# GpSimd raises a quarter of the adjacency chunks to the power -1

## The edit

For chunks 3, 7, 11 and 15 of each block, GpSimd copies the chunk to its `inv` buffer with 1e-18 added and then raises it to the power -1, in place; ScalarE makes logarithm and exponential for the other twelve only. The waits are recounted to match. The semaphores `powered` and `guarded` and a column `minus1` are new.

```diff
+POWERED = (3, 7, 11, 15)
+LOGGED = tuple(c for c in range(MCH) if c not in POWERED)
...
+            nc.gpsimd.memset(s["minus1"][:], -1.0)
...
         @block.gpsimd
         def _(pool):
 
+            def power(ub, c):
+                n, v = width(c), inv[c % NINV]
+                hold(pool, adj_in[c % MBUF], (16 * MCH // MBUF) * ub + 16 * (c // MBUF + 1), held)
+                hold(pool, weighted, MCH * ub + (c + 1), held)
+                nc.gpsimd.tensor_scalar(v[:, 0:n], adj[:, c % MBUF, 0:n], s["tiny"][:, 0:1], None, ALU.add).then_inc(guarded, 1)
+                hold(pool, guarded, len(POWERED) * ub + (POWERED.index(c) + 1), held)
+                nc.gpsimd.tensor_tensor(v[:, 0:n], v[:, 0:n], s["minus1"][:, 0:1].to_broadcast([P, n]), ALU.pow).then_inc(powered, 1)
+
             pool.dma_start(x_in[:], x_dram[:, 0:UB]).then_inc(x_loaded, 16)
+            for c in POWERED:
+                power(0, c)
             with pool.Fori(0, NUB - 1) as b:
                 hold(pool, x_made, b + 2, held)
                 pool.dma_start(x_in[:], x_dram[:, bass.ds((b + 1) * UB, UB)]).then_inc(x_loaded, 16)
+                for c in POWERED:
+                    power(b + 1, c)
                 hold(pool, out_made, b + 2, held)
                 pool.dma_start(out[:, bass.ds(b * UB, UB)], x_out[:]).then_inc(out_stored, 16)
                 hold(pool, out_stored, 16 * b + 16, out_left)
...
 
             def invert(ub, c):
                 n, v = width(c), inv[c % NINV]
-                act.wait_ge(logged, MCH * ub + (c + 1))
+                act.wait_ge(logged, len(LOGGED) * ub + (LOGGED.index(c) + 1))
                 nc.scalar.activation(v[:, 0:n], v[:, 0:n], ACT.Exp, scale=-1.0).then_inc(inverted, 1)
 
             def raise_(ub, c):
             def chunks(ub, b, last):
                 for c in range(MCH):
                     then = (ub, c + AHEAD) if c < MCH - AHEAD else None if last else (ub + 1, c + AHEAD - MCH)
-                    if then:
+                    if then and then[1] in LOGGED:
                         log(*then)
                     raise_(ub, c)
-                    if then:
+                    if then and then[1] in LOGGED:
                         invert(*then)
                     if b is not None:
                         piece(b, c)
             def square(ub, c):
 
                 n, v = width(c), inv[c % NINV]
-                dve.wait_ge(inverted, MCH * ub + (c + 1))
+                if c in POWERED:
+                    dve.wait_ge(powered, len(POWERED) * ub + (POWERED.index(c) + 1))
+                else:
+                    dve.wait_ge(inverted, len(LOGGED) * ub + (LOGGED.index(c) + 1))
                 nc.vector.scalar_tensor_tensor(out=v[:, 0:n], in0=v[:, 0:n], scalar=-2.0, in1=v[:, 0:n],
                                                op0=ALU.add, op1=ALU.mult).then_inc(squared, 1)
 
```

More of the change, by code:

```diff
@@ L1545, in second_half @@
         logged, inverted, raised, weighted = sem("m_logged"), sem("m_inverted"), sem("m_raised"), sem("m_weighted")
-        squared = sem("m_squared")
+        squared, powered = sem("m_squared"), sem("m_powered")
+        guarded = sem("m_guarded")
         x_made = sem("m_x_made")
@@ L1896, in layer_kernel @@
             "sign": sb("sign", [P, LOGP]), "eps": sb("eps", [P, 1]),
-            "tiny": sb("tiny", [P, 1]), "minus2": sb("minus2", [P, 1]),
+            "tiny": sb("tiny", [P, 1]), "minus2": sb("minus2", [P, 1]), "minus1": sb("minus1", [P, 1]),
             "chunks": sb("chunks", [P, 1], I32), "row_first": sb("row_first", [P, 1], I32),
```

## The program it belongs to

```python
def sensitivity(r, mu, sigma):                 # mu = 1.0, sigma = 0.5
    return jnp.exp(-(1.0 / r - 1.0 / mu) ** 2 / (2.0 * sigma * sigma))
msg = z @ W + B                                # z: the layer-normalised x
sens = sensitivity(dist_matrix, MU, SIGMA)
weights = jnp.where(dist_matrix < CUTOFF, sens, 0.0)     # CUTOFF = 1.0
x = x + weights @ msg
```

## Baseline

| What | Value |
| --- | --- |
| time, median of 2 | 6400.27 us |
| span of the profiled execution | 6394.6 us |
| busy over the span: TensorE, VectorE, ScalarE, GpSimd | 70%, 61%, 46%, 20% |
| weighing pass, L1843 | 320 times, mean 2726 ns |
| granted TensorE clock, 4000 to 6000 us | 0.92 |

### Its profile

How to read it: one execution, slowest core, us unless ns; L and a number is a source line. 1 busy time by engine, 2 the same in 40 slices (tenths; PEclk the granted TensorE clock), 3 DMA queues, 4 the chain that set the end, 5 groups by cost and what they waited for, 6 DMA issues and landing times. The chain is left out here.

```text
span 6394.6 us, 40968 instructions
## 1 busy us (share of the span) xinstructions
PE 4505.6 (70%) x12075; PEld 2102.7 (33%) x12075; DVE 3917.9 (61%) x3433; ACT 2957.4 (46%) x2085; POOL 1266.5 (20%) x1254
## 2 busy tenths in 40 slices
PE   7873987799992141111129968889988898889888
PEld 3431444444441021111104333333333333333333
DVE  4698778890000117555523367878778777878785
ACT  5000111100000020000013379999999999999995
POOL 0100000006677428777520000000000000000000
PEclk7786998899996555555569989999999999999999
DMA  2793665568880101111013244444444444444441
GB/s 82 321 429 145 250 228 200 202 264 341 303 303 24 65 11 20 17 21 21 19 32 81 59 166 163 163 162 159 155 164 162 160 154 157 170 153 162 159 162 37
DMA packets 151728, 966.86 MB, mean 151 GB/s; under 512 B 43116, under 2 KB 70114, under 8 KB 80242
## 3 DMA queue, kind: packets, MB, share of 16 engines
q1 hardware_dynamic: 96870, 871.94, 37.7%
q0 software_dynamic: 47024, 83.10, 4.2%
q10 hardware_dynamic: 7776, 11.10, 0.5%
HBM read 879.10 MB, written 86.90 MB: 151 GB/s over the span
## 5 line engine op out<-in xcount | busy, mean ns | idle before, releaser
L1672 PE MATMUL m_acc<-m_adj,m_msg 128*128 128x500 f32 x3160 | 1540.5, 640 | 339.8 <-DVE m_adj L1843 337.7
L429 PE MATMUL f_acc<-f_adj,h_items 128*128 128x500 f32 x3160 | 1334.4, 583 | 36.7 <-DMA f_b_user<-b_user 18.3
L1843 DVE SCALAR_TENSOR_TENSOR m_adj<-m_adj,y 128x2500 f32<-128x2500 f32 x320 | 872.4, 2726 | 265.2 <-ACT y L1744 263.6
L1672 PEld LDWEIGHTS m_acc<-m_adj,m_msg 128*128 128x128 f32 x3160 | 641.7, 209 | 1195.0 <-issue 774.9
L1836 DVE SCALAR_TENSOR_TENSOR y<-y 128x2500 f32<-128x2500 f32 x320 | 871.7, 2724 | 16.8 <-ACT y L1739 8.0
L429 PEld LDWEIGHTS f_acc<-f_adj,h_items 128*128 128x128 f32 x3160 | 598.2, 190 | 761.2 <-issue 727.8
L1734 ACT ACTIVATE y<-m_adj,tiny 128x2500 f32<-128x2500 f32 x320 | 748.8, 2340 | 0.7
L1744 ACT ACTIVATE y<-y,minus 128x2500 f32<-128x2500 f32 x320 | 747.8, 2337 | 1.3 <-DVE y L1836 1.3
L1739 ACT ACTIVATE y<-y 128x2500 f32<-128x2500 f32 x320 | 718.4, 2245 | 0.1
L530 DVE TENSOR_TENSOR keys<-keys 128x1024 f32<-128x1024 f32 (+1 forms) x346 | 548.0, 1584 | 269.1 <-ACT keys L499 113.0
L932 POOL DMA_INDIRECT a_got<-d_table,a_index x512 | 605.8, 1183 | 161.2 <-issue 155.7
(11 more groups left out here) (312 smaller groups left out, 3837.9 us busy)
## 6 DMA issues: line engine op xcount, KB each, us to landing
m_adj<-adj_t SPq DMA_DIRECT2D x300, 1250.0 KB, 5.3
f_adj<-adj_t SPq DMA_DIRECT2D x180, 2000.0 KB
d_sums<-f_blank POOLq DMA_DIRECT2D x48, 1056.0 KB, 167.7
f_adj<-adj_t SPq DMA_DIRECT2D x20, 1750.0 KB
e_spread<-d_gates SPq DMA_DIRECT2D x80, 250.0 KB, 5.4
m_adj<-adj_t SPq DMA_DIRECT2D x20, 1000.0 KB, 4.7
d_end_id<-f_place,f_target POOLq DMA_INDIRECT x512
a_got<-d_table,a_index POOLq DMA_INDIRECT x512, 2.4
```

The lines of the kernel that those rows point to most:

```text
L429: ins = nc.tensor.matmul(acc[:, 0:UB], s["h"][:, c * CT + k, :], adj[:, c % NBUF, k * UB:(k + 1) * UB], start=(c == 0 and k == 0), stop=False)
L1672: ins = nc.tensor.matmul(acc[:, 0:UB], msg[:, c * MT + k, :], adj[:, c % MBUF, k * UB:(k + 1) * UB], start=(c == 0 and k == 0), stop=(c * ...
L1843: nc.vector.scalar_tensor_tensor(out=r, in0=r, scalar=1.0, in1=v[:, 0:n], op0=ALU.is_lt, op1=ALU.mult).then_inc(weighted, 1)
```

## Measured

Slower: a run takes 464.9% more time than it did.

The kernel after takes 36134.36 us (median of 2 runs, 36132.44 to 36136.28) against 6400.27 us: 5.649 times as long, 95% interval 5.638 to 5.660. The profiled execution has a span of 36134.7 us.

What follows compares the result with a forecast made beforehand. ScalarE was taken to bound the pass before, GpSimd's loop after: 37 + 7.9 us, 45 to 46 a chunk, a block of 183 instead of 129.7 us, 53 x 20 = 1070 us more, 7470 us; range 6150 to 9300.

Steps and rivals of the forecast that it cites:

- The price of the power: GpSimd, chunks 3, 7, 11, 15: some sixteen fill-like passes, 35 us a power, about 37 us with the guarded copy.
- The loop: Second pass: four powers chained with square, last exponential and weighing, T + 7.9 us each; hidden up to T about 24.
- the way back: From GpSimd's power to the weighing that frees its buffer: square 2.76, last exponential 2.36, weighing about 2.7, together 7.9 us.
- VectorE held by GpSimd's reads: Second pass: VectorE's two-operand square and weighing cannot run beside GpSimd's reading; end 8830 us, chance one in three.
- The rival's own sum: Second pass, a block: VectorE's 103 us and 4 x 37 of GpSimd add up to 251 us; chance one in three.
- ScalarE bounds the pass: Second pass: ScalarE, busy 483 of 500 us, sets the pace, TensorE close behind; at most about 15 us a block to gain.
- The sign: Whole kernel: slower 0.68, within 2% 0.08, faster by over 2% 0.24.
- 24 us by the prediction's loop: Second pass: GpSimd's copy and power hide up to about 24 us together; beyond, each microsecond costs four per block.

## Afterwards

### Why the prediction was wrong: a power that costs eleven times the estimate

The main cause of the result is the price of the power on GpSimd: 397.7 us for one chunk with every other engine at rest, 159 ns for each element of a partition. The 80 powers take 30360 us in the kernel after, and the kernel grew by 29734 us, from 6400 to 36134.

- **The price of the power failed.** No row had it, and the prediction took sixteen times GpSimd's plain fill, 35 us, as a judgement. The measured power is 182 fills (397.7 against 2.18 us). A sum with the same operands takes 4.35 us, so the price lies in the operation and not in its form; it is the same for elements of 1e-18 and for elements from 1 up, and a tenth of the elements costs a tenth (40.2 us). This one term put the time outside the range. The range was drawn around a guess as if the guess had an upper bound; the only bound the rows gave was the lower one, 2.2 us.
- **The loop was the right mechanism, with a second term too small.** The power of a chunk waits for the weighing of the chunk four before, and its result goes through VectorE and ScalarE back to that weighing; so GpSimd's work counts in full once it is long. But the way back was taken as 7.9 us (square, exponential, weighing). With fills of 46.5 us in GpSimd's place, which hold up nobody, it measured 14.8 us a turn: VectorE's fixed order puts the weighing of the chunk before and the square of the next one in between, and the end of a block adds to it. With both terms as measured the loop gives the kernel after: 1518 us of powers, 39 of copies and 4 x 14.8 are 1616 us, the block's length. (A slip of the prediction is small beside this: four turns of 37 us for copy and power and 7.9 us for the way back are 180 us, and it went on with 183, 60 us over the pass.)
- **VectorE held by GpSimd's reads was the rival, at one in three, and it is there.** A weighing of 2.76 us stood for 328.7 us under one power. With fills of 46.5 us instead, no square and no weighing was longer than 2.77 us. The Trainium skill (SBUF — State Buffer, "Who interferes with whom") states that a VectorE instruction with two SBUF inputs contends with a GpSimd instruction that reads SBUF, not with one that only writes it; the traces agree in both halves. But the hold isn't the cause of the result. GpSimd is 86% of the chain, and its gap behind a power, 13.3 us, is the 13.2 us behind the fills; what contention adds is about 5 us a chunk (copies of 9.5 for 6.6 us, powers of 399.7 for 397.7), some 400 us in all. Its price shows where GpSimd's work is short: with a sum in place of the power the kernel took 6923 us, and with five fills of the same length 6375 us, so the reads cost 548 us. The rival's own sum, VectorE's 103 us and GpSimd's time one after the other, would be 103 + 4 x 404.3 = 1720 us a block at the measured power and copy. The block is 1616: the last chunk's power is 80 us shorter, and the gaps between GpSimd's turns hold only 59 of VectorE's 103 us; the rest gets done beside its copies and powers.
- **"ScalarE bounds the pass" failed too, and only the experiment shows it.** From 483 busy us in 500 the prediction concluded that taking the logarithm and the first exponential of four chunks from ScalarE would give some 15 us a block, 300 us in all. With five fills in place of copy and power, where GpSimd's part costs nothing, the kernel took 6375 us against 6398, in one run of each: 24 us less. Of the 21.5 us between the spans of that kernel and of the kernel before in their traces, 4 us lie ahead of the pass, where nothing was changed (its first square starts at 3744.92 instead of 3748.88 us) and 17 in the first block, up to its closing sum (3842.85 instead of 3863.53). That block has no experts, and there ScalarE, never idle, does set the pace: the squares follow one another every 6.7 us before and mostly every 5.35 us with the fills. The later blocks repeat in 129.7 us as before, with ScalarE busy 109.6 instead of 125.5 us. TensorE works 114 us of such a block and waits 15 us for weighings, at the same places in both kernels: 6.21 us behind the closing sum, 5.33 us behind a group of expert activations, and two waits of 1.8 to 1.9 us. The changed chunks leave these places alone; behind the activations, for one, the logarithm of chunk 9 stands in the way, and chunks 3, 7, 11 and 15 were changed. So this change had nothing to win in the steady blocks, even with a free inverse. Whether other chunks would have shortened these waits, no run tested.

The sign was right, at 0.68 for slower, and for the loop's reason; faster had 0.24. The term that decided the size was the one for which there was no row.

### What to carry to other kernels

Before a function goes to GpSimd, run it once, alone, on one tile at the end of the kernel: seven instructions gave here what no reading of the profile could. Where a price is not known from a row, give the range the tail that the ignorance has, or say how large the price must be for the sign to turn and leave the size open. Here that was 24 us by the prediction's loop, and 17.6 us with the measured way back (a quarter of the block's 129.7 us less 14.8), for work that reads nothing; a copy and a sum, 11.2 us alone, cost 8% by their reads. And an engine that is busy 97% of a stage isn't thereby its limit: if it only keeps pace with another engine at fixed meeting points, time taken from it turns into waiting at those points.

### What the runs showed of the hardware that was not expected

- GpSimd's power of float32 takes 159 ns for each element of a partition over 128 partitions (397.7 us for 2,500; 40.2 for 250), a sum with a broadcast column 1.7 ns (4.35 us), a sum with one operand and a column of scalars 2.6 ns (6.6 us), a fill 0.87 ns (2.18 us).
- The sum of a tile with a broadcast column (4.35 us) is faster than the copy that adds a column of scalars (6.6 us), though both add one number per partition to 2,500 elements.
- GpSimd lets VectorE go before its instruction ends: under a power of 400.3 us, the weighing ended 331 us after the power's start, with 69 us of the power to go. Under a power of 2,000 elements, 318.9 us long, a weighing ended with 71 us to go. Under a power of 250 elements a weighing took only 3.16 us, though the power took 41.7. This is as if the power read some 430 elements ahead of its arithmetic (an estimate: 69 us at 159 ns each); the three sizes fit it, and no run tested it by itself.
- Small instructions are held as well: a multiplication of 128 x 500 by two operands took 6.2 us under the guarded copy and 0.74 us before.
